# A 71-block expert loop: VectorE's copy of the turned rows moved between two products, and the last additions moved ahead of a barrier

## The edit

VectorE's step in the expert phases gets another order. Before: copy and place of block n+1, the first addition, low part of n-1, product of n, drain, second addition. After: low part of n-1, copy of block n+2, product of n, place of n+2, then both additions with a drain between them. The copy is thus made one block further ahead, and its place in the sequence is between low part and product; `block_in` is split in two. Edges of the loops follow. The additions of groups 13 to 15 stand ahead of VectorE's last phase barrier instead of behind it.

```diff
-            def block_in(n, v, m):
+            def block_copy(n, v):
                 dve.wait_ge(s_block_turned, n + 1)
                 dve.tensor_copy(eT[v % 2][:, :, :], ...).then_inc(s_block_T, 1)
+            def block_place(v, m):
                 dve.scalar_tensor_tensor(out=places[:, cols(m, HALVES)], ...).then_inc(s_block_places, 1)
...
                 def step(n, v, ahead=True, merge=None):
                     u = v % 2
+                    block_low(n - 1, 1 - u)
                     if ahead:
-                        block_in(n + 1, (v + 1) % XE, n + 1 - n0)
+                        block_copy(n + 2, (v + 2) % XE)
+                    block_mult(n, u)
+                    if ahead:
+                        block_place((v + 2) % XE, n + 2 - n0)
                     if merge is not None:
                         combine_last(*merge, 0)
-                    block_low(n - 1, 1 - u)
-                    block_mult(n, u)
-                    if merge is not None:
                         dve.drain()
                         combine_last(*merge, 1)
...
             experts(1)
-            phase_end(dve, 4)
             for g in range(MERGED + 1, NG):
                 for k in range(K):
                     for j in range(NJ):
                         combine_last(g, g % LAST, j, k)
                     dve.drain()
+            phase_end(dve, 4)
```

More of the change, by code:

```diff
@@ L1364, in step @@
                     u = v % 2
+                    block_low(n - 1, 1 - u)
                     if ahead:
-                        block_in(n + 1, (v + 1) % XE, n + 1 - n0)
+                        block_copy(n + 2, (v + 2) % XE)
+                    block_mult(n, u)
+                    if ahead:
+                        block_place((v + 2) % XE, n + 2 - n0)
                     if merge is not None:
                         combine_last(*merge, 0)
-                    block_low(n - 1, 1 - u)
-                    block_mult(n, u)
-                    if merge is not None:
                         dve.drain()
                         combine_last(*merge, 1)
-                block_in(n0, 0, 0)
-                block_in(n0 + 1, 1, 1)
+                for n in range(2):
+                    block_copy(n0 + n, n)
+                    block_place(n, n)
+                block_copy(n0 + 2, 2)
                 block_mult(n0, 0)
[L1378 to L1382, removed]
-                    for b in range(XE):
-                        step(i * XE + (n0 + 2 + b), (2 + b) % XE)
-                if f:
+                block_place(2, 2)
+                step(n0 + 1, 1)
+                if f == 0:
+                    with dve.Fori(0, (NBLK - 8) // XE) as i:
+                        for b in range(XE):
+                            step(i * XE + (n0 + 2 + b), (2 + b) % XE)
+                    for b in range(XE):
+                        step(n0 + NBLK - 6 + b, (2 + b) % XE, ahead=b < XE - 1)
+                else:
+                    with dve.Fori(0, LAST) as i:
+                        for b in range(XE):
+                            step(i * XE + (n0 + 2 + b), (2 + b) % XE)
                     with dve.Fori(0, MERGED // LAST) as i:
@@ L1390, in experts @@
                     for b in range(XE):
-                        step(n0 + (LAST + MERGED) * XE + 2 + b, (2 + b) % XE, merge=(MERGED, 0, b))
+                        step(n0 + (LAST + MERGED) * XE + 2 + b, (2 + b) % XE, ahead=b < XE - 1, merge=(MERGED, 0, b))
                 step(n1 - 2, 2, ahead=False)
```

## What the kernel has to compute

```python
def ffn(x):                                    # [8192, 128]
    logits = x @ gate_w                        # 8 experts, two per token
    top_v, top_i = jax.lax.top_k(logits, 2)
    top_p = jax.nn.softmax(top_v, axis=-1)
    combine = zeros((T, 8)).at[arange(T)[:, None], top_i].add(top_p)
    g = einsum('th,ehi->tei', x, Wg)           # i = 352
    u = einsum('th,ehi->tei', x, Wu)
    d = einsum('tei,eih->teh', silu(g) * u, Wd)
    shared = silu(x @ Sg) * (x @ Su) @ Sd
    return einsum('te,teh->th', combine, d) + shared
x = x + 0.5 * ffn(layernorm(x))
x = x + linear_attention(layernorm(x))         # running sums over 256 positions
x = x + 0.5 * ffn(layernorm(x))
```

## The kernel as it stood

| | before |
|---|---|
| median of 3 runs | 1232.82 us (1232.35 to 1232.91) |
| profiled execution | 1228.27 us, span 1226.5 us |
| TensorE busy | 1002.4 us (82%) |
| VectorE busy | 901.5 us (73%) |
| GpSimd busy | 839.6 us (68%) |
| ScalarE busy | 649.2 us (53%) |

### One profiled run, no edit

One profiled execution on the slowest core, in us unless ns is written; L12 is line 12 of the kernel. 1 busy time (PEld: TensorE's weight loads), 2 busy tenths in 40 slices (PEclk: granted clock), 3 DMA queues, 4 the chain that ended last, 5 costly groups with the idle time before them and its releaser, 6 DMA issues. The chain is left out here.

```text
span 1226.5 us, 31850 instructions
## 1 busy us (share of the span) xinstructions
PE 1002.4 (82%) x9014; PEld 744.1 (61%) x9015; DVE 901.5 (73%) x2403; ACT 649.2 (53%) x1402; POOL 839.6 (68%) x875
## 2 busy tenths in 40 slices
PE   2656666999999945888888888988874999999993
PEld 1434444888998943455555555555542788888882
DVE  6678783666666645788888888888874568888884
ACT  4557551555555533465666665655522455555552
POOL 4677773777777753557777877877645377777674
PEclk8799896999999977999999999999985899999996
DMA  9411112222222210101111001100002233444432
GB/s 277 111 52 50 49 60 82 79 82 78 80 78 81 71 44 31 35 21 40 40 40 34 34 34 52 34 20 23 21 24 79 63 97 118 125 126 127 142 119 71
DMA packets 68610, 86.64 MB, mean 71 GB/s; under 512 B 13004, under 2 KB 56209, under 8 KB 68558
## 3 DMA queue, kind: packets, MB, share of 16 engines
q1 hardware_dynamic: 51278, 52.15, 14.5%
q0 software_dynamic: 17280, 33.87, 8.4%
HBM read 44.74 MB, written 43.04 MB: 72 GB/s over the span
## 5 line engine op out<-in xcount | busy, mean ns | idle before, releaser
L547 POOL DMA_INDIRECT expert_results<-ey,eidx x284 | 288.6, 1016 | 71.2 <-issue 65.5
L536 POOL DMA_INDIRECT routed_rows<-row,idx x256 | 252.5, 986 | 73.5 <-issue 69.4
L726 ACT ACTIVATE esil<-PSUM 128x768 f32<-128x768 f32 x142 | 115.2, 811 | 245.6 <-PE PSUM L866 237.2
L864 PE MATMUL PSUM<-eT,WGU 128*128 128x256 f16 x852 | 234.8, 276 | 4.0 <-issue 1.4
L865 PE MATMUL PSUM<-eT,WGU 128*128 128x256 f16 x852 | 234.1, 275 | 0.0
L866 PE MATMUL PSUM<-eT,WGU 128*128 128x256 f16 x852 | 234.1, 275 | 0.0
L1202 DVE SCALAR_TENSOR_TENSOR ehT<-eh,ehT 128x768 f16<-128x768 f32 x142 | 136.1, 958 | 119.3 <-ACT ehT L731 119.3
L561 POOL TENSOR_TENSOR space<-qk,val 128x1152 f32<-128x1152 f32 x64 | 138.4, 2173 | 74.5 <-DVE shift L1252 51.1
L864 PE MATMUL PSUM<-WD,ehT 128*128 x852 | 164.5, 220 | 9.5 <-ACT ey L740 5.5
L865 PE MATMUL PSUM<-WD,ehT 128*128 x852 | 161.8, 221 | 0.0
L866 PE MATMUL PSUM<-WD,ehT 128*128 x852 | 161.3, 220 | 0.0
(11 more groups left out here) (215 smaller groups left out, 2297.4 us busy)
## 6 DMA issues: line engine op xcount, KB each, us to landing
xe<-routed_rows SPq DMA_DIRECT2D x142, 130.0 KB
space<-expert_results SPq DMA_DIRECT2D x32, 512.0 KB, 3.3
expert_results<-ey,eidx POOLq DMA_INDIRECT x284
X<-in_L_attn_x_dram SPq DMA_DIRECT2D x16, 256.0 KB, 4.3
routed_rows<-row,idx POOLq DMA_INDIRECT x256, 2.3
out_dram<-X SPq DMA_DIRECT2D x16, 256.0 KB
routed_rows<-pad_rows SPq DMA_DIRECT2D x24, 130.0 KB
space<-in_L_ffn_Wg_dram SPq DMA_DIRECT2D x1, 1408.0 KB, 8.5
```

Source lines behind the costliest of these rows:

```text
L536: pool.indirect_dma_start(routed, bass.IndirectOffsetOnAxis(ap=idx[u][:, k, j:j + 1], axis=0), row[u][:, j, :], None).then_inc(s_scattered ...
L547: pool.indirect_dma_start(result, bass.IndirectOffsetOnAxis(ap=eidx[u][:, h:h + 1], axis=0), ey[u][:, h, :], None, bounds_check=K * T - 1, ...
L726: act.activation(esil[u][:, :], PSUM[:, 1536 * u:1536 * u + 768], ACT.Silu, scale=2.0 ** -(SX + SWT)).then_inc(s_block_silu, 1)
L864: pe.matmul(dst, a[0], b[0], start=start, stop=False)
```

## On the chip

Faster: a run takes 1.2% less time than it did.

The changed kernel takes 1216.35 us (median of 4 runs, 1215.94 to 1217.83), beside 1232.59 us before (4 runs, 1227.70 to 1232.91). The ratio is 0.988, with an interval of 0.9853 to 0.9906: 1.2% faster. The forecast was 1229.5 us, in a range of 1225.0 to 1232.6. Run again on another chip, the changed kernel took 1217.22 us beside 1230.85 us before (ratio 0.9887), 13.6 us less; the 16.2 us between the medians above rest on four runs each. The profiled execution took 1215.99 us, with a span of 1214.2 us against 1226.5.

What follows compares the result with a forecast made beforehand. The prediction took TensorE to bound both expert phases. It summed 2.1 to 3.1 us from the end and about 0.7 us from the loop, some 3.3 us off 1232.8, to 1229.5 us, range 1225.0 to 1232.6.

Steps and rivals of the forecast that it cites:

- credited the loop with 0.7 us: Expert loops: VectorE's reordering was credited with 0 to 1.5 us, entered in the sum as about 0.7 us.
- TensorE sets the pace, not VectorE: Both expert phases: TensorE bounds them, busy 49.8 of 50 us in the first and 49.2 in the second.
- The earlier copy relieves a wait that is hardly there: Second expert phase: TensorE's transposes waited for VectorE's copy only 0.2 us in 170 us.
- Both additions can stand ahead of the low part; the product has slack: Second phase: additions fit VectorE's 0.45 us idle per block; the product, delayed some 0.4 us, has slack before ScalarE's next rounding.
- The end: After the last barrier: groups 13 and 14 added earlier save 3.1 us, stores take back up to 1: 2.1 to 3.1.
- The strongest way to the other side: Expert loops: product 0.4 us later, a down product in each of 142 blocks waits 0.03 us more; 4.3 lost, 1234 us.

Runs made afterwards that it cites:

- copy last: Changed kernel with VectorE's copy and place put behind both additions: 1234.01 us beside 1230.62 before (ratio 1.0023).

## Looking back

### Why the prediction was wrong

**The main cause, shown.** In the second expert phase the kernel before was not bound by TensorE. It was bound by a chain of dependences that passes through VectorE's copy of the turned rows and closes every two blocks: up products, SiLU, rounding and low part of the block before, product, copy of the block after next, its gate and up products. The second addition of each block, with its drain, stood in this chain between the product and the copy. Taking these two out of it, with the copy still behind the product, brought the second phase from 244.1 to 233.7 us, and the time, with the better end of the change in it, from 1229.65 to 1217.15 us. Putting the copy behind both additions instead made that phase 248.8 us. Putting two idle additions at the old places of the other expert phase made that phase 11.8 us longer (232.6 to 244.4 us), and at the new places, in the changed kernel, 0.9 us. The forecast had credited the loop with 0.7 us. Of the 12.3 us between the two traces 11.7 lie in the second expert phase (244.1 to 232.4 us). With the whole loop changed and the end left as it was the kernel took 1217.32 us.

**"TensorE sets the pace, not VectorE": wrong for the second phase.** The step rested on TensorE's busy time, 49.2 of 50 us. But on the page the ends of matmuls are modelled and overlap the next start, so a product that starts 0.34 us late shows as 0.18 us of idle time, and a shorter delay as none. The count of matmuls said otherwise: 568 in 50 us where the other phase, with the same products in each block, had 603. The prediction read these 6% and then found no place for them. They were the whole size of the loop's gain: 3.56 us a block before, 3.35 after, 0.21 us over the 52 blocks with additions is 10.9 us.

**"The earlier copy relieves a wait that is hardly there": this is the step that failed.** The prediction took the 0.2 us in 170 that the profile names as a wait for the copy for all that the copy cost, and put the 12.2 us of gaps under "issue" beside it as something the change would not touch. When the register load of the next expert number was moved from between the gate and up products to ahead of the transposes, in the kernel before, 9.8 us of waits for that very copy appeared in the same 170 us (9.7 on weight loads, with 4.9 on matmuls nearly all at the same times), and the gaps between gate and up products went. So those gaps, which the profile puts down to "issue", were for the most part the late copy's doing: 33 of the 38. With only the second addition and its drain taken out from between product and copy these 33 were gone too. The other five come once in eight blocks, with the turn of TensorE's loop, and stayed in the changed kernel at 0.37 us each. The likely mechanism, argued and not shown, is that TensorE's instruction stream stands at the copy's semaphore, starts without lead, and comes to the register load before it has handed over enough products to cover it. The Trainium skill describes such a split (Perfetto Trace Analysis, Sequencer Loop: engine instructions are pushed into a queue, control instructions are executed by the sequencer in microcode); the traces agree in so far as the gap stands at the register load and, but for one block in eight, appears only with a late copy. One run gives it no support: with the load put behind all 18 gate and up products of the changed kernel the time was 1217.29 us beside 1217.22. In the loop the load itself is the smaller part: moved away, it took the blocks from 3.56 to 3.49 us, and the chain kept the rest. The whole kernel fell to 1219.12 us by that move, nearly as far as by the change, but only 4.6 of the 10.2 us between the spans lie in the second phase; 3.4 lie in the first and 2.3 in the attention phase between them.

**"Both additions can stand ahead of the low part; the product has slack": right.** Low part to product went from 0.88 to 1.21 us and nothing behind it slipped: SiLU to rounding stayed at 0.71 us and rounding to low part at 0.87. The idle time which VectorE had ahead of its low parts, 21.6 us, was read as VectorE waiting for ScalarE and ScalarE for TensorE; the walk was not taken on to TensorE waiting for VectorE's copy, where it closes. The idle time only told where the additions cost nothing.

**The end: right.** Forecast were 2.1 to 3.1 us. The end of the span behind the last transposes fell from 30.3 to 27.6 us, and with this part alone the time went from 1229.65 to 1227.3 us. The last load now takes 3.94 us from issue to the first addition, as the timeline shows:

```profile
1205.23 0.33 SPq L413 DMA_DIRECT2D space<-expert_results  x1
1205.61 6.32 SPq L436 DMA_DIRECT2D out_dram<-X  x3
1209.17 2.35 DVE L1424 SCALAR_TENSOR_TENSOR X<-space,PR,X 128x128 f32<-128x128 f32 x8 [6.46 <-DMA space<-expert_results]
```

Against 3.3 us in the page's median that is 0.6 us given back, inside the 1 us that the forecast had set aside. That the stores of two groups beside it are the reason is not shown: the last load took 3.2 us in the kernel before and 3.9 us here, but the load ahead of it in the kernel before, with one store behind it, took 4.0 us.

**The strongest way to the other side**, a product 0.4 us later that delays the down products, did not happen: the product came 0.33 us later behind the low part, and the blocks got shorter.

**What stays open.** The attention phase between the two, whose source is the same, took 516.5 to 518.8 us in six of the thirteen traces, 521.7 to 522.9 in six others, and 519.8 in one. All six of the slower group have VectorE's new order, so some 3 us of the gain were given back there; moving the register load on top of it put the phase back to 517.1 and 518.1 us and the whole to some 1210.5. The granted clock over the phase was 0.92 to 0.94 in all of them and does not separate the groups. Nothing run here tells why. Nor was it tested how much of the chain's loss is the addition (0.35 us) and how much its drain; together they made 0.57 us between low part and copy.

### What to carry to other kernels

When two phases do the same work, compare the instructions that pass in equal time before trusting busy shares of pipelined products: 568 against 603 showed the loss that 49.2 against 49.8 us hid. The busy time of the weight loads, 41.6 against 44.9 us, showed it too. A small wait for an operand doesn't show that its producer has slack; walk the dependences around until they close, and look for optional work (here an addition of 0.35 us and a drain) between two members, because it costs there and is free one place further on. An edit that adds idle work at such a place, or moves the work off it, tells which of the two a place is. Gaps charged to issue behind a late semaphore may belong to the semaphore; moving the control instruction away makes the wait visible.

### What the runs showed of the hardware

The copy of 128 x 512 f16 from PSUM took 0.42 us, and TensorE's first up product came 1.56 to 1.64 us behind its end in the mean where the copy was late, in three kernels (before, copy last, idle additions in the first phase); with the register load moved away it was 1.49 us, of which 0.5 lay before the first product. Where the register load stood behind a late copy, weight loads stood idle for 0.15 to 0.45 us, once 0.73 (1030 to 1200 us of the kernel before), in the middle of a run of products, though neither its wait nor the copy's was named; with the copy in time such a gap, of 0.37 us, came in one block of eight. The fastest kernel of the study is the changed one with the register load ahead of the transposes, 1210.33 and 1210.76 us on two chips, and most of what it gained over the changed kernel (4.8 of 6.8 us between the spans on one chip) came from a phase whose text had not been changed.
